# Near bias corrections placed between the score pair and the pair of maximum products in each half step of attention

### What does this kernel compute?

```python
scores = jnp.einsum('bhqd,bhkd->bhqk', Q, K) / jnp.sqrt(jnp.float32(hd))
pos = jnp.arange(Tt)[None, :] - jnp.arange(Tt)[:, None]
idx = jnp.clip(pos + TB_LEN // 2, 0, TB_LEN - 1)
scores = scores + jax.nn.sigmoid(et_gate) * time_bias[:, :, idx] + is_gate
attn = jax.nn.softmax(scores, axis=-1)
context = jnp.matmul(attn, V)
...
x = x + attn_out @ Wo.T + bo + moe(xn)      # top 2 of 8 experts
```

### Which lines change?

In each half step of every step, the near corrections are issued directly behind the score pair, and the maximum products behind them. No instruction is added or removed. In steps without near corrections the order stays as it was. Where a step has a transpose of the context (`ctx_T`), it stays directly behind the first score pair.

```diff
                     if step == CTX0_STEP:
                         ctx_T(u, 0)
+                    near_scores(step, 0)
                     maxima_at(u, step, 0)
-                    near_scores(step, 0)
                     values_behind(u, step, 0)
                     scores(u, step, 1)
+                    near_scores(step, 1)
                     maxima_at(u, step, 1)
-                    near_scores(step, 1)
                     values_behind(u, step, 1)
```

### What does the profiler show before the change?

How to read it: one execution, slowest core, us unless ns; L and a number is a source line. 1 busy time by engine, 2 the same in 40 slices (tenths; PEclk the granted TensorE clock), 3 DMA queues, 4 the chain that set the end, 5 groups by cost and what they waited for, 6 DMA issues and landing times. The chain is left out here.

```text
span 1657.5 us, 32685 instructions
## 1 busy us (share of the span) xinstructions
PE 1487.6 (90%) x12110; PEld 883.3 (53%) x12111; DVE 958.6 (58%) x2362; ACT 736.7 (44%) x1039; POOL 367.6 (22%) x403
## 2 busy tenths in 40 slices
PE   2775589999999999999999989999999999999665
PEld 1664134444444444444444347777777777777454
DVE  3556889889999999999999112222222222222167
ACT  2332057667777777777777832222222222222111
POOL 7552127776400000000000001111111111111144
PEclk8997589999999999999999989999999999999867
DMA  3574455543576333322330510100111100101198
GB/s 109 193 216 121 146 134 75 97 96 65 97 177 160 44 47 47 47 31 31 37 46 9 146 25 32 32 32 32 32 33 33 32 32 32 32 32 32 42 263 228
DMA packets 140112, 130.38 MB, mean 79 GB/s; under 512 B 81438, under 2 KB 114336, under 8 KB 139874
## 3 DMA queue, kind: packets, MB, share of 16 engines
q1 hardware_dynamic: 123314, 81.14, 23.5%
q0 software_dynamic: 16544, 47.58, 9.9%
q10 hardware_dynamic: 144, 0.13, 0.0%
HBM read 75.94 MB, written 52.60 MB: 78 GB/s over the span
## 5 line engine op out<-in xcount | busy, mean ns | idle before, releaser
L896 ACT ACTIVATE probs<-sc 128x1024 f32<-128x1024 f32 x512 | 522.7, 1025 | 215.3 <-PE sc L812 157.3
L928 DVE CUSTOM_DVE_ANT_0 biased<-sm,bias_qk 128x512 bf16<-128x512 f32 x640 | 415.9, 688 | 39.2 <-PE sm L771 29.4
L1057 PE MATMUL gu<-w_gu,xsT 128*128 x1136 | 350.6, 462 | 0.8 <-ACT xsT L1108 0.6
L1032 POOL DMA_INDIRECT y_dram<-ys,row_of x71 | 68.2, 960 | 961.9 <-ACT ys L1128 961.9
L1057 PEld LDWEIGHTS gu<-w_gu,xsT 128*128 128x128 f32 x1136 | 211.6, 191 | 107.9 <-issue 3.7
L771 PE MATMUL sm<-stack 62*128 62x512 f32 x1024 | 233.9, 453 | 37.1 <-DVE rowmax L928 18.1
L798 PE MATMUL sc<-stack 64*128 64x512 f32 x1024 | 257.5, 499 | 5.9 <-DMA stack<-maxT 5.9
L931 DVE TENSOR_REDUCE rowmax<-sm 128x1 f32<-128x512 f32 x384 | 247.3, 686 | 12.7 <-PE sm L771 4.1
L1158 DVE TENSOR_TENSOR hid<-silu,gu 128x352 f32<-128x352 f32 x142 | 74.0, 521 | 288.3 <-ACT silu L1117 288.3
L798 PEld LDWEIGHTS sc<-stack 64*128 64x128 f32 x1024 | 95.8, 184 | 212.9 <-issue 187.5
L1076 PE MATMUL yp<-w_dn,hidT 128*128 x852 | 195.7, 379 | 0.9 <-DVE hidT L1153 0.9
(11 more groups left out here) (155 smaller groups left out, 1236.8 us busy)
## 6 DMA issues: line engine op xcount, KB each, us to landing
stack<-qk_dram SPq DMA_DIRECT2D x192, 128.0 KB
qk_dram<-w_gu SPq DMA_DIRECT2D x32, 512.0 KB, 3.1
w_gu<-w_gu_in POOLq DMA_DIRECT2D x16, 704.0 KB, 4.7
xs_dram<-w_gu POOLq DMA_DIRECT2D x18, 512.0 KB, 3.3
xs<-xs_dram SPq DMA_DIRECT2D x71, 128.0 KB, 2.0
yin<-y_dram POOLq DMA_DIRECT2D x32, 256.0 KB, 5.4
w_dn<-w_dn_in SPq DMA_DIRECT2D x5, 1024.0 KB, 11.8
w_gu<-x_in SPq DMA_DIRECT2D x8, 512.0 KB, 4.6
```

The source lines that it names most:

```text
L896: nc.scalar.activation(probs[:, step % 2, 2 * hp:2 * hp + 2, :], sc[:, 2 * hp:2 * hp + 2, :], ACT.Exp, scale=1.0 / SCALE_INV).then_inc(sem ...
L928: nc.vector.tensor_tensor_reduce(biased[:, slot], sm[:, slot, :], bias_qk[:, at:at + HALF], 1.0, LOWEST, ALU.add, ALU.max, to).then_inc(se ...
L1032: pool.indirect_dma_start(mem["y_dram"], bass.IndirectOffsetOnAxis(ap=mem["row_of"][:, t:t + 1], axis=0), ys[:, t % 2, :], None).then_inc( ...
L1057: last = nc.tensor.matmul(gu[:, 2 * j + which, 0:IC], xsT[:, s, k, :], w_gu[:, bass.ds(e * (KT * GUW) + (k * GUW + which * I + j * IC), IC ...
```

### What were the times without the change?

| what | value |
|---|---|
| median of 3 executions | 1658.34 us (1657.38 to 1665.59) |
| profiled execution, its own time / its span | 1659.44 us / 1657.5 us |
| TensorE matmul busy | 1487.6 us (90%) |
| VectorE busy | 958.6 us (58%) |
| ScalarE busy | 736.7 us (44%) |
| exponential L896, 128x1024 | x512, 1025 ns each |
| maximum with near bias L928 / without L931, 128x512 | x640, 688 ns / x384, 686 ns each |
| stretch 450 to 650 us (200 us of attention) | TensorE 195.84, VectorE 184.46, ScalarE 144.13 us busy, granted TensorE clock 1.00 |

### What was expected?

The prediction took TensorE's stream in attention's half steps with corrections as the limit: 1658 + 45 - 7 = 1696 us, named as 1692 us, range 1658 to 1712, chance of slower 0.77.

### Faster or slower?

Run time went up by 5.1%.

The changed kernel takes 1748.47 us (median of 4, 1736.26 to 1755.5) against 1661.96 us for the kernel before (median of 4, beside it): ratio 1.0513, interval 1.0435 to 1.0592. The profiled execution took 1754.64 us, its span is 1752.7 us, 95.2 us more than before.

What follows compares the result with a forecast made beforehand.

Steps and rivals of the forecast that it cites:

- TensorE's stream is the limit in half steps with corrections: Attention's half steps with near corrections: TensorE without waits, 1.38 us each; VectorE needs about 1.29 us, ScalarE 1.02 us.
- The earlier exponential buys little: Attention's half steps with corrections: an exponential earlier by the length of the maximum products buys little by itself.
- Parting score and maximum pair costs 0.17 us: Half steps with corrections: 0.43 + 0.42 = 0.85 us apart instead of 0.68; about 265 half steps, 45 us.
- The remaining 0.70 us of the half step, corrections and values, stays unchanged: Half steps with corrections: corrections and values together take 0.70 us in either order.
- its two gaps: Score pair with corrections directly behind, 0.43 us; maximum pair without a score pair just ahead, 0.42 us.
- the chance that the maximum pair overlaps with the corrections: Maximum pair directly behind corrections: if it overlaps with them, the loss is half; hence 1692 us named instead of 1696.
- Where the maximum products wait for a ring slot nothing is lost, and about 7 us come back: Two or three places a unit with the ring full: corrections no longer wait behind the maximum pair, 0.2 us back each.

### Why the prediction named the right direction and too small a loss

**The main cause.** The new order makes TensorE change between two tile shapes four times in a half step where it did twice. Score and maximum pairs use the array as tiles of 64 rows by 128 columns, corrections and values as tiles 32 columns wide. The 190-column half step grew from 1.38 to 1.71 us, 0.33 us for two more changes, about 0.16 us each (0.33 / 2); the 292 half steps with corrections and maximum products grew by 97.7 us in the profiled execution, some 26 us of it from a lower granted clock, and the span by 95.2 us. With the corrections still directly behind their score pair but the values moved ahead of the maximum pair, which brings the changes back to two, the half step took 1.38 us again and the kernel 0.9995 of the time before. With the eight corrections replaced by two products over the same columns in the pairs' own shape, old and new order took 1651.34 and 1649.03 us. In the old order with one correction of eight moved between the pairs, which also makes four changes, the half step took 1.76 us and the kernel 1769.23 (one execution).

The Trainium skill, "TensorEngine Tiling (Array Packing)", section "Key Properties", states that changing the tiling mode, and not merely the tile, drains TensorE. The runs agree in which neighbours cost and which don't; a drain itself is seen in no trace here. The Trainium skill, "TensorE: Matmul & The Clock Gate", section "Single matmul latency", puts the part of a lone product's latency that does not stream at about 166 ns at the full clock; as an estimate from that page, two more drains would be 0.33 us a half step if each costs that much. The measured growth is 0.33 with whole groups moved, but 0.38 with one product moved and 0.14 where one change was added, so the runs agree in size and not to the digit.

**TensorE's stream is the limit in half steps with corrections.** Right. The maxima and the exponential kept their durations (688 and 1024 ns), and only their waits for TensorE grew, by 59.5 us (98.7 - 39.2) and 87.9 us (303.2 - 215.3).

**The earlier exponential buys little.** Right for the kernel's time: with corrections and values both ahead of the maximum pair, and so an earlier exponential at no cost in TensorE's stream, the kernel was as fast as before within 0.4%. Its profiled execution ran longer at the lower clock (27 us of attention against 3), so the gain by itself was not measured.

**Parting score and maximum pair costs 0.17 us.** Right within 0.02 us: the two took 0.34 + 0.33 = 0.67 us side by side and 0.43 + 0.43 = 0.86 us apart, 0.19 us more.

**The remaining 0.70 us of the half step, corrections and values, stays unchanged.** This is the step that failed. They had been neighbours of one shape too, and the change parted them as well: the corrections went from 0.18 to 0.28 us and the values from 0.54 to 0.57, together from 0.72 to 0.85, 0.13 us more. So the term was 0.33 us and not 0.17 a half step. The half steps with the context's transpose, in which the prediction let nothing be lost because the pairs were parted already, show this part by itself. Corrections and values, before and then after:

```profile
605.85 0.40 PE L812 MATMUL sc<-near,anti 96*32 96x252 bf16 x8
606.08 0.61 PE L828 MATMUL pv<-probs,v_tail 128*32 128x256 f32 x8
606.62 0.50 PE L798 MATMUL sc<-stack 64*128 64x512 f32 x2
```

```profile
615.60 0.40 PE L812 MATMUL sc<-near,anti 96*32 96x252 bf16 x8
615.93 0.50 PE L771 MATMUL sm<-stack 62*128 62x512 f32 x2
616.36 0.64 PE L828 MATMUL pv<-probs,v_head 128*32 128x256 f32 x8
616.93 0.49 PE L798 MATMUL sc<-stack 64*128 64x512 f32 x2
```

From the corrections on it was 0.23 us to the next group and is 0.33; from the values on it was 0.54 and is 0.57. These half steps went from four changes of shape to five (the transpose, 128 by 128, is a third shape) and from 2.21 to 2.35 us. The prediction took its two gaps from places where one pair stood alone, and treated them as a property of that pair of neighbours; a count of the changes of shape in the whole half step would have given four against two and pointed to the other two groups. It then shaded the forecast to 1692 us for the chance that the maximum pair overlaps with the corrections, which was the wrong way.

**Where the maximum products wait for a ring slot nothing is lost, and about 7 us come back.** The first half held, the second was too large. In the 31 half steps of 252 columns whose maximum pair had started late the time went from 1.78 to 1.76 us. Another 13, in which the values had waited for the copy of the context, went from 1.91 to 1.76. Together that is under 3 us back (31 x 0.02 + 13 x 0.15 = 2.6).

**What the forecast had no term for.** In the profiled execution some 24 us of the growth is not in the medians, most of it at the lower clock: TensorE waited 1.78 us at the start of a unit, and about 1.7 us later the granted clock fell to 0.50, at which the half step takes 2.89 us. The executions of the changed kernel with a granted clock of 0.943 and 0.945, close to the 0.946 of the profile before, took 1742.31 and 1736.26 us, 80 and 74 us above the median before; those with 0.933 and 0.936 took 1754.64 and 1755.5. Whether the new order makes such a fall likelier was not tried.

### What carries over to other kernels?

Write down the tile shape (rows by columns of the stationary operand) of each group of products in TensorE's order and count the changes over one full round of the loop, its end to its start included. Groups of like shape belong side by side: here one product of 190 columns alone between two pairs cost 0.38 us a half step, while moving whole groups so that the count stayed at two left the kernel's time as it was. Price every group that the new order parts from a like neighbour, not only the two that it visibly separates. In a kernel like this, whose limit is TensorE's stream, an order that releases another engine earlier is worth a try only if it keeps that count.

### What did the runs show of the hardware beyond expectation?

Part of a group's length is paid at its borders: a pair of 64-row products of 512 columns takes 0.34 or 0.33 us beside a like pair and 0.43 us alone, and the next group starts later without any recorded wait, as TensorE reads as busy all the while (198.35 of 200 us after, 195.84 before, for less work done: 2137 matmul instructions against 2385 in 450 to 650 us). A change of type between fp32 and bf16 within one tile shape cost little: with bf16 products of the pairs' shape between the pairs rather than behind them, the median half step differed by +0.03 us at 190 and +0.08 at 62 columns and the kernel was not slower (1651.34 and 1649.03 us). Which part of the shape decides, the 64-row halves or the 32-column strips, was not separated: the transpose of the context (128 by 128) also starts 0.43 us behind its score pair, which speaks for any shape other than that of the pairs.
